# The row shift sent in two portions, and its transposition moved to block 3 of a unit step

## The chip, the core and the metric

The kernel runs on one core of a Trainium2 chip. The metric is the device time of one launch in microseconds (us), the median over executions.

## What is computed

One post-layernorm block on x of 16 batches, 1024 tokens, 256 channels. Attention has 16 heads of 16 dimensions. Each head's softmax gets a bias from the head before it, so the heads of one batch form a chain; batches are independent. Then comes a mixture of 8 experts, one for each token, with a residual and a layernorm behind either half.

```python
for i in range(H):
    q_rot = _apply_rotary(q[:, i], cos, sin)
    k_rot = _apply_rotary(k[:, i], cos, sin)
    att = jnp.einsum('btd,bsd->bts', q_rot, k_rot) * scale
    if cascade_bias is not None:
        att = att + cascade_w[i - 1] * cascade_bias
    att = jnp.where(causal, -jnp.inf, att)
    att = jax.nn.softmax(att, axis=-1)
    out_i = jnp.einsum('bts,bsd->btd', att, v[:, i])
    cascade_bias = jnp.mean(att, axis=1, keepdims=True)
```

## The kernel before, in words

**Units and steps.** A unit is one head of one batch: 256 units, ordered so that four batches (slots 0 to 3) take turns and a slot meets its next head four units later. The program is a long list of steps. Outside attention they only carry side work; inside, step `x_` (0 to 258) has eight blocks `i` = 0 to 7. Unit u goes through three stages in steps u, u + 2 and u + 3:

- Pass A (step u, `fill_a` L625 to L645): TensorE multiplies 128 queries at a time with the keys up to the diagonal, blocks a0 to a7 of changing length. VectorE (`row_max`, L962 to L979) takes the negated row maximum and writes the scores to SBUF, and ScalarE (`exp_a`, L838) exponentiates them with a row sum.
- The shift of a row is minus its maximum minus the logarithm of its row sum. GpSimd works it out at the start of step u + 1 from a first guess of the logarithm (`guess`, from the bits of the row sum, L1294), ScalarE's exp of minus the guess (`egl`, L864) and a series in what is lacking.
- Pass B (step u + 2, `fill_b` L647 to L664): the transposed scores, keys on partitions, with the shift added inside the matmul, so that one exp (`exp_b`, L850) gives final probabilities, and their sum over queries (`col_sum`). Its block b0 is already filled at the end of step u + 1, in block 7 (`FILL_ORDER`, entry `next`). `att_v` (L666 to L690) multiplies the probabilities with the values.

**How shift and bias reach the matmul.** An extra row of the q stack holds the shift against ones in the k stack, an extra row of the k stack the bias against ones in the q stack. Each value is split into three bf16 parts (`three_parts`, L1276 to L1284), one row each. GpSimd writes them as columns of `bits` (bias of unit x_-3 in columns 0 to 23, shift of unit x_-1 in columns 24 to 47). A stage called `rows` sends them once in each step: TensorE transposes `bits` into a side bank (L713), VectorE copies the result to `rowsT` (L1008), SyncE starts two DMAs, shift into q_stack (L1473) and bias into k_stack (L1477). `fill_b` of block b0 waits for the first, `fill_a` of a0 of the next step for the second; both are the next things TensorE has in its queue at the turn of two steps.

**What sets the order of work.** Every engine runs its own queue in program order. In block i TensorE runs `FILL_ORDER[i]` (a4, a5 in block 3; b5, b6 in block 4; a6, a7 in block 5; b7 in block 6; the next b0 in block 7), then `att_v` by `VALUE_ORDER` (in block 4 the products of b2 and b3), then `rows` if it is planned there, then its side stages. VectorE takes `TAKE_ORDER[i]` (row maxima 4 and 5 in block 3, none in block 4, 6 and 7 in block 5), then the side stages of the block, `rows` first. SyncE sends at most one `load_stack` DMA of 128 KB in each block of slots 2 and 3 (L1409 to L1426, the next head's rows), in block 1 of slot 2's steps the four `head_out` DMAs (L1463), and then the side stages, `rows` first.

**The planner** (`timetable`, L212 to L390) places side work: rotating and splitting of q and k for later heads (`qk_a` to `qk_send`, 112 chunks inside the loop), values, projection and layernorm (`f_...`), routing (`r_...`) and the experts' tiles (`t_...`; `t_weights` starts a DMA of 384 KB). It hands out two side banks of PSUM. `rows` goes into the first block from `TURN_AT` on that has a free bank, and holds it for two blocks. A stage that needs a bank for n blocks may have bank 0 only if n fits before `TURN_AT`:

```python
if inside and i >= TURN_AT and not turned:
    free = [b for b in banks if banks[b] <= t]
...
to_turn = (TURN_AT - i) % TB if inside else TB
free = [b for b in banks if banks[b] <= t and (
    b or not inside or s.hold <= (to_turn or TB))]
```

`qk_a` holds a bank for 3 blocks. `qk_turn` on VectorE (L1018, L1019) feeds `qk_sin` on GpSimd (L1337, L1341), then `qk_first` (L1345) splits the result, all in GpSimd's queue ahead of the next step's `guess`.

**GpSimd at the start of a step** (L1286 to L1328): `guess`; the bias (1 operation and 4 for its parts); the shift (maximum minus guess, then, behind `egl`, ten operations of the series, then 4 for its parts), each on 128 x 8 elements and most waiting for the one before through `s_small`.

## Time and profile before

| what | value |
|---|---|
| median of 3 runs | 3963.1 us (3959.21 to 3964.87) |
| the profiled execution, its own time | 3960.96 us |
| its span, first to last instruction | 3959.2 us |
| TensorE matmul busy | 3241.4 us, 82% |
| ScalarE busy | 3138.6 us, 79% |
| VectorE busy | 2635.2 us, 67% |
| GpSimd busy | 2168.3 us, 55% |
| mean granted TensorE clock | 0.948 |
| mean of one matmul of pass A, 99 rows (L644) | 336 ns |
| mean of one matmul of pass B, 102 rows (L661) | 340 ns |

The span is 1.8 us shorter than the time of the execution that it comes from. Attention runs from about 70 us to 3725 us, and behind it stand the last group's projection and experts. Busy shares are means over stretches with different limits, and so the shares of this table don't say what ends a wait.

### The profile page before, as it was taken

The numbers are of one execution on the slowest core, as the hardware profiler recorded it, in microseconds if no ns is written. First come the engines' busy times: TensorE is split into PE (matmuls) and PEld (weight loads), VectorE is DVE, ScalarE is ACT, GpSimd is POOL, SyncE is SP. The second block draws the span as 40 slices with busy tenths as digits, with TensorE's granted clock in tenths as the row PEclk, the third lists the DMA queues.
The fourth block names the chain that finished last, engine by engine and source line by source line (L and its number), as shares of the span: only waits on it lengthen the run. The fifth ranks groups of instructions, "written<-read, shape, count | busy, mean of one in ns | idle before, by whom it ended". The sixth has DMA issues, their size and how long they took to land. (4 is left out here: it accounts for less than half of the span.)

```text
span 3959.2 us, 86418 instructions
## 1 busy us (share of the span) xinstructions
PE 3241.4 (82%) x26666; PEld 1725.1 (44%) x26666; DVE 2635.2 (67%) x7958; ACT 3138.6 (79%) x8899; POOL 2168.3 (55%) x6216
## 2 busy tenths in 40 slices
PE   5788888888888888887888888888888888888755
PEld 3344344434444444443444444444444444444444
DVE  6566566656777676766776766766776766776546
ACT  3799999998878877887878877878877888888534
POOL 5566456645555566665545466665654534554327
PEclk8899999999999999999999999999999999999967
DMA  4332333333342334343334234343442423443355
GB/s 156 78 70 70 69 66 66 70 73 86 102 108 66 95 100 119 102 105 79 87 91 112 68 90 106 78 124 97 98 110 66 105 56 85 104 100 91 89 152 164
DMA packets 218847, 371.32 MB, mean 94 GB/s; under 512 B 45653, under 2 KB 161117, under 8 KB 206288
## 3 DMA queue, kind: packets, MB, share of 16 engines
q1 hardware_dynamic: 201936, 323.72, 33.2%
q0 software_dynamic: 15360, 37.87, 3.6%
q8 instruction: 213, 3.49, 0.4%
q10 hardware_dynamic: 1088, 4.19, 0.3%
q14 instruction: 250, 2.05, 0.2%
HBM read 261.86 MB, written 104.92 MB: 93 GB/s over the span
## 5 line engine op out<-in xcount | busy, mean ns | idle before, releaser
L977 DVE CUSTOM_DVE_ANT_0 att_a<-scores,window 128x128 f32<-128x128 f32 (+7 forms) x2048 | 1494.9, 755 | 964.9 <-PE scores L644 686.4
L838 ACT ACTIVATE att_a<-att_a,neg_max 128x128 f32<-128x128 f32 (+7 forms) x2048 | 1576.7, 770 | 374.9 <-DVE neg_max L977 366.7
L850 ACT ACTIVATE att_t<-scores 128x1024 f32<-128x1024 f32 (+7 forms) x2048 | 1308.8, 639 | 180.4 <-PE scores L663 167.1
L661 PE MATMUL scores<-q_stack,k_stack 102*128 102x512 bf16 (+3 forms) x3072 | 833.0, 340 | 444.9 <-DVE neg_max L977 259.7
L687 PE MATMUL pv<-att_t,v_sb 128*32 128x128 f32 (+1 forms) x13312 | 892.8, 328 | 30.9 <-DVE o_sb L995 20.2
L644 PE MATMUL scores<-k_stack,q_stack 99*128 99x512 bf16 (+3 forms) x3072 | 696.5, 336 | 50.2 <-ACT att_t L850 20.4
L687 PEld LDWEIGHTS pv<-att_t,v_sb 128*32 128x32 f32 x13312 | 472.9, 110 | 463.6 <-issue 231.1
L661 PEld LDWEIGHTS scores<-q_stack,k_stack 102*128 102x128 bf16 x3072 | 243.6, 99 | 921.3 <-DVE neg_max L977 618.8
L663 PE MATMUL scores<-identb,mask 128*128 128x128 bf16 x2048 | 460.6, 225 | 0.0
L850 ACT ACTIVATION_READ_ACCUMULATOR att_t<-scores 128x1 f32 x2048 | 402.1, 196 | 0.0
L838 ACT ACTIVATION_READ_ACCUMULATOR att_a<-att_a,neg_max 128x1 f32 x2048 | 390.2, 191 | 0.0
L1294 POOL TENSOR_SCALAR guess<-row_sum 128x8 f32<-128x8 int32 x256 | 51.8, 202 | 607.8 <-ACT att_a L838 597.8
L644 PEld LDWEIGHTS scores<-k_stack,q_stack 99*128 99x128 bf16 x3072 | 252.1, 100 | 291.6 <-issue 122.7
L1337 POOL TENSOR_TENSOR swapped<-swapped,sine 128x512 f32<-128x512 f32 x120 | 155.0, 1292 | 301.2 <-DVE swapped L1019 301.2
L727 PE MATMUL side<-xT,w_qkv 128*128 128x512 f32 x460 | 258.9, 646 | 26.1 <-DMA xT<-in_xt 22.4
L663 PEld LDWEIGHTS scores<-identb,mask 128*128 128x128 bf16 x2048 | 204.6, 100 | 99.2 <-issue 47.3
L1381 POOL DMA_INDIRECT out<-runner_r,out_id x140 | 145.7, 1041 | 101.7 <-DVE runner_r L1262 52.6
L1374 POOL DMA_INDIRECT runner_r<-x_rows,in_id x140 | 142.2, 1015 | 76.2 <-DVE out_id L1219 36.4
L1345 POOL TENSOR_SCALAR parts<-rotated 128x512 bf16<-128x512 f32 x112 | 168.9, 1509 | 9.1
L813 PE MATMUL side<-runner_r 128*128 128x128 f32 x1040 | 155.8, 296 | 17.6 <-DVE runner_r L1244 6.2
L977 DVE DVE_READ_ACCUMULATOR2_ANT neg_max<- 128x1 f32 x2048 | 168.2, 82 | 0.0
L1341 POOL TENSOR_TENSOR rotated<-swapped,by_cos 128x512 f32<-128x512 f32 x120 | 154.9, 1291 | 17.1
(349 smaller groups left out, 4300.7 us busy)
## 6 DMA issues: line engine op xcount, KB each, us to landing
runner_r<-in_experts SPq DMA_DIRECT2D x140, 384.0 KB, 4.2
qk_parts<-parts SPq DMA_DIRECT2D x128, 384.0 KB, 3.1
q_stack<-qk_parts SPq DMA_DIRECT2D x378, 128.0 KB
k_stack<-qk_parts SPq DMA_DIRECT2D x378, 128.0 KB
xT<-in_xt SPq DMA_DIRECT2D x28, 1024.0 KB, 5.4
head_out<-o_sb SPq DMA_DIRECT2D x252, 64.0 KB, 2.1
x_rows<-finisher_f SPq DMA_DIRECT2D x28, 514.0 KB, 4.1
finisher_f<-head_out SPq DMA_DIRECT2D x56, 256.0 KB, 4.8
```

What stands on the lines that cost most here:

```text
L644: made = engine.matmul(scores[:, c0:c1], qs[0:ROWS_A, i * P:(i + 1) * P], ks[0:ROWS_A, c0 - base:c1 - base], start=True, stop=True)
L661: engine.matmul(scores[:, c0:c1], ks[0:ROWS_B, j * P:(j + 1) * P], qs[0:ROWS_B, j * P + c0 - base:j * P + c1 - base], start=True, stop=True)
L663: engine.matmul(scores[:, base:base + P], mask[:, :], identb[:, :], start=False, stop=True, skip_group_check=True).then_inc(s_b_filled, 1)
L687: made = engine.matmul(dst, lhsT, src, start=(j == 0), stop=(p == TB - 1), skip_group_check=True)
L727: made = engine.matmul(room, w_qkv[:, k, col:col + P], xT[x_room(m)[0]][:, k, c % 2 * WB:(c % 2 + 1) * WB], start=(k == 0), stop=(k == KT ...
L813: made = engine.matmul(room[:, two * P:(two + 1) * P], r.w_gu[:, k, two, :], r.xwT[:, k * P:(k + 1) * P], start=(k == 0), stop=(k == KT - 1))
L838: engine.activation(taken, taken, EXP, scale=-1.0, bias=neg_max[:, n, i:i + 1], accum_out=row_sum[:, n, i:i + 1]).then_inc(s_exp_a, 1)
L850: engine.activation(att_t[:, ring:ring + end - base], scores[:, base:end], EXP, accum_out=col_sum[:, n, j:j + 1]).then_inc(s_exp_b, 1)
L977: engine.tensor_tensor_reduce(out=att_a[:, ring:ring + end - base], in0=scores[:, base:end], in1=window[:, T - (end - base):T], op0=ALU.ad ...
L1337: ev = small(engine.tensor_tensor(crossed, crossed, sine[:, cols], ALU.mult))
L1341: engine.tensor_tensor(rotated[:, b, :], crossed, straight, ALU.add).then_inc(s["qk_sin"], 1)
L1345: engine.tensor_scalar(parts[:, n % NPARTS, 0, :], rotated[:, n % 2, :], SCALE if n // 2 % 2 == 0 else 1.0, None, ALU.mult).then_inc(s["qk ...
```

## The change

The shift is sent in two portions that the matmul adds up: maximum minus guess in three bf16 parts as before, and what the guess lacks (`lack`, the series) in two. So q_stack gets five rows for the shift, not three, `bits` has 64 columns in place of 48, and pass B contracts 104 rows in place of 102. GpSimd splits the guess's part interleaved with the bias ahead of its wait for `egl`; behind that wait stand the series (in another form) and two operations for the parts. `TURN_AT` is 3 in place of 4.

```diff
@@ -63,7 +63,10 @@
     PRODUCTS = 6
     ROWS_QK = PRODUCTS * HD
     ROWS_A = ROWS_QK + NPART
-    ROWS_B = ROWS_A + NPART
+
+    NSHIFT = NPART + 2
+    ROWS_B = ROWS_A + NSHIFT
+    TURNED = (NPART + NSHIFT) * TB
     Q_PARTS = (0, 0, 0, 1, 1, 2)
     K_PARTS = (0, 1, 2, 0, 1, 0)
     SCALE = HD ** -0.5
@@ -79,7 +82,7 @@
     LN2 = 0.6931471805599453
     WB = 512
     STRIP = 32
-    TURN_AT = 4
+    TURN_AT = 3
     QUADS = SLOTS * TB // 4
     BATCH = 2
     NET = 4
@@ -419,14 +422,16 @@
         minus_half = sb("minus_half", [P, 4])
         guess = sb("guess", [P, TB])
         egl = sb("egl", [P, TB])
+        ratio = sb("ratio", [P, TB])
         d_ = sb("d_", [P, TB])
-        shiftv = sb("shiftv", [P, TB])
         square = sb("square", [P, TB])
         poly = sb("poly", [P, 2, TB])
-        rest = sb("rest", [P, TB])
+        lack = sb("lack", [P, TB])
+        shiftv = sb("shiftv", [P, TB])
         biasv = sb("biasv", [P, TB])
-        bits = sb("bits", [P, 2 * NPART * TB], BF16)
-        rowsT = sb("rowsT", [2 * NPART * TB, 2, P], BF16)
+        rest = sb("rest", [P, 2, TB])
+        bits = sb("bits", [P, TURNED], BF16)
+        rowsT = sb("rowsT", [TURNED, 2, P], BF16)
         o_sb = sb("o_sb", [P, 2, SLOTS, 2 * P])
 
         class Columns:
@@ -710,7 +715,7 @@
                             if x_ >= 3:
                                 pe.wait_ge(s_biased, biased_count(x_ - 3))
                             wait_bank(pe, stage.before)
-                            engine.transpose(bank_ap(stage.bank)[0:2 * NPART * TB, 0:P // 2].bitcast(BF16), bits[:, :],
+                            engine.transpose(bank_ap(stage.bank)[0:TURNED, 0:P // 2].bitcast(BF16), bits[:, :],
                                              identb[:, :]).then_inc(s_rows, 1)
                 for stage in st.stages:
                     kind, n = stage.kind, stage.key
@@ -1005,7 +1010,7 @@
                         if 0 <= was < UNITS and coords(was)[1] < NH - 1:
                             hh = head(was) + 1
                             dve.wait_ge(s_bias[hh % 2][was % SLOTS], 16 * (hh // 2 + 1))
-                        engine.tensor_copy(rowsT[:, x_ % 2, :], room[0:2 * NPART * TB, 0:P // 2].bitcast(BF16)).then_inc(
+                        engine.tensor_copy(rowsT[:, x_ % 2, :], room[0:TURNED, 0:P // 2].bitcast(BF16)).then_inc(
                             s_rows_out, 1)
                     elif kind == "qk_turn":
                         cols = slice(n % 2 * WB, (n % 2 + 1) * WB)
@@ -1273,15 +1278,15 @@
                 own[0] += 1
                 return own[0]
 
-            def three_parts(value, first, sem):
-                part = [bits[:, first + i * TB:first + (i + 1) * TB] for i in range(NPART)]
-                ev = small(engine.tensor_copy(part[0], value))
-                pool.wait_ge(s_small, ev)
-                ev = small(engine.tensor_tensor(rest[:, :], value, part[0], ALU.subtract))
-                pool.wait_ge(s_small, ev)
-                ev = small(engine.tensor_copy(part[1], rest[:, :]))
-                pool.wait_ge(s_small, ev)
-                engine.tensor_tensor(part[2], rest[:, :], part[1], ALU.subtract).then_inc(sem, 1)
+            def part(first, i):
+                return bits[:, first + i * TB:first + (i + 1) * TB]
+
+            def two_parts(value, first, k):
+
+                left = rest[:, k, :]
+                yield small(engine.tensor_copy(part(first, 0), value))
+                yield small(engine.tensor_tensor(left, value, part(first, 0), ALU.subtract))
+                yield small(engine.tensor_copy(part(first, 1), left))
 
             for t, st in enumerate(steps):
                 x_, i = st.x, st.i
@@ -1294,38 +1299,58 @@
                         engine.tensor_scalar(guess[:, :], row_sum[:, n, :].bitcast(I32), LN2 / 2 ** 23,
                                              0.0298 - 127 * LN2, ALU.mult, ALU.add).then_inc(s_guess, 1)
                     w = x_ - 3
-                    if 0 <= w < UNITS and coords(w)[1] < NH - 1:
+                    biased = 0 <= w < UNITS and coords(w)[1] < NH - 1
+                    shifted = 0 <= u < UNITS
+                    ev_b = ev_s = 0
+                    pool.wait_ge(s_rows, x_ - 1)
+                    if shifted:
+                        n = u % 2
+                        pool.wait_ge(s_guess, u + 1)
+                        ev_s = small(engine.tensor_tensor(shiftv[:, :], neg_max[:, n, :], guess[:, :], ALU.subtract))
+                    if biased:
                         h = coords(w)[1]
                         pool.wait_ge(s_exp_b, blocks_done(w, TB - 1))
                         pool.wait_ge(s_set_up, CASCADE)
-                        pool.wait_ge(s_rows, x_ - 1)
-                        ev = small(engine.tensor_scalar(biasv[:, :], col_sum[:, w % 2, :], w_cas[:, h:h + 1], None, ALU.mult))
+                        ev_b = small(engine.tensor_scalar(biasv[:, :], col_sum[:, w % 2, :], w_cas[:, h:h + 1], None, ALU.mult))
+
+                    shift_at, bias_at = NPART * TB, 0
+                    of_shift = two_parts(shiftv[:, :], shift_at, 0) if shifted else iter(())
+                    of_bias = two_parts(biasv[:, :], bias_at, 1) if biased else iter(())
+                    for _ in range(3):
+                        if shifted:
+                            pool.wait_ge(s_small, ev_s)
+                            ev_s = next(of_shift)
+                        if biased:
+                            pool.wait_ge(s_small, ev_b)
+                            ev_b = next(of_bias)
+                    if shifted:
+                        pool.wait_ge(s_small, ev_s)
+                        small(engine.tensor_tensor(part(shift_at, 2), rest[:, 0, :], part(shift_at, 1), ALU.subtract))
+                    if biased:
+                        pool.wait_ge(s_small, ev_b)
+                        engine.tensor_tensor(part(bias_at, 2), rest[:, 1, :], part(bias_at, 1), ALU.subtract).then_inc(s_biased, 1)
+                    if shifted:
+
+                        pool.wait_ge(s_eguess, u + 1)
+                        ev = small(engine.tensor_tensor(ratio[:, :], row_sum[:, n, :], egl[:, :], ALU.mult))
                         pool.wait_ge(s_small, ev)
-                        three_parts(biasv[:, :], 0, s_biased)
-                    if 0 <= u < UNITS:
-                        n = u % 2
-                        pool.wait_ge(s_guess, u + 1)
-                        less = small(engine.tensor_tensor(shiftv[:, :], neg_max[:, n, :], guess[:, :], ALU.subtract))
-                        pool.wait_ge(s_eguess, u + 1)
-                        ev = small(engine.tensor_tensor(d_[:, :], row_sum[:, n, :], egl[:, :], ALU.mult))
+                        small(engine.tensor_scalar(poly[:, 0, :], ratio[:, :], -5 / 3, None, ALU.add))
+                        ev = small(engine.tensor_scalar(d_[:, :], ratio[:, :], -1.0, None, ALU.add))
+                        pool.wait_ge(s_small, ev - 1)
+                        ev_p = small(engine.tensor_tensor(poly[:, 1, :], poly[:, 0, :], poly[:, 0, :], ALU.mult))
                         pool.wait_ge(s_small, ev)
-                        ev = small(engine.tensor_scalar(d_[:, :], d_[:, :], -1.0, None, ALU.add))
+                        ev = small(engine.tensor_tensor(square[:, :], d_[:, :], d_[:, :], ALU.mult))
+                        pool.wait_ge(s_small, ev_p)
+                        ev = small(engine.tensor_scalar(poly[:, 0, :], poly[:, 1, :], 1 / 4, 7 / 18, ALU.mult, ALU.add))
                         pool.wait_ge(s_small, ev)
-                        small(engine.tensor_tensor(square[:, :], d_[:, :], d_[:, :], ALU.mult))
-                        small(engine.tensor_scalar(poly[:, 1, :], d_[:, :], 1 / 5, -1 / 4, ALU.mult, ALU.add))
-                        ev = small(engine.tensor_scalar(poly[:, 0, :], d_[:, :], 1 / 3, -1 / 2, ALU.mult, ALU.add))
+                        ev = small(engine.tensor_tensor(square[:, :], square[:, :], poly[:, 0, :], ALU.mult))
                         pool.wait_ge(s_small, ev)
-                        small(engine.tensor_tensor(poly[:, 1, :], poly[:, 1, :], square[:, :], ALU.mult))
-                        ev = small(engine.tensor_tensor(shiftv[:, :], shiftv[:, :], d_[:, :], ALU.subtract))
+                        ev = small(engine.tensor_tensor(lack[:, :], square[:, :], d_[:, :], ALU.subtract))
                         pool.wait_ge(s_small, ev)
-                        ev = small(engine.tensor_tensor(poly[:, 1, :], poly[:, 1, :], poly[:, 0, :], ALU.add))
+                        ev = small(engine.tensor_copy(part(shift_at, NPART), lack[:, :]))
                         pool.wait_ge(s_small, ev)
-                        ev = small(engine.tensor_tensor(poly[:, 1, :], poly[:, 1, :], square[:, :], ALU.mult))
-                        pool.wait_ge(s_small, ev)
-                        ev = small(engine.tensor_tensor(shiftv[:, :], shiftv[:, :], poly[:, 1, :], ALU.subtract))
-                        pool.wait_ge(s_small, ev)
-                        pool.wait_ge(s_rows, x_ - 1)
-                        three_parts(shiftv[:, :], NPART * TB, s_shifted)
+                        engine.tensor_tensor(part(shift_at, NPART + 1), lack[:, :], part(shift_at, NPART),
+                                             ALU.subtract).then_inc(s_shifted, 1)
                 for stage in st.stages:
                     kind, n = stage.kind, stage.key
                     if kind == "qk_sin":
```

## Rows read from the trace of the kernel before

**Rows 1.** Busy time: us, PE PEld DVE ACT POOL, clock, DMA share, GB/s

```profile
105.00:917.00 812.00, 691.97 (x5835) 321.41 (x5837) 488.03 (x1332) 748.34 (x2141) 453.26 (x1460) 0.98 0.30 68
917.00:3725.00 2808.00, 2352.43 (x19777) 1262.81 (x19775) 1949.05 (x5928) 2272.13 (x6482) 1555.88 (x4590) 0.96 0.38 94
```

**Rows 2.** Waits of TensorE, 105 to 917 us (waiter <- releaser: us, times, longest)

```profile
PE scores L661 <- DMA q_stack<-rowsT: 9.0, 10, 2.0
```

**Rows 3.** The same, 917 to 3725 us

```profile
PE scores L661 <- DMA q_stack<-rowsT: 58.7, 25, 6.6
```

**Rows 4.** Timeline of TensorE: first and last of the 12 long waits

```profile
432.80 0.39 PE L661 MATMUL scores<-q_stack,k_stack 102*128 102x512 bf16 x1 [2.02 <-DMA q_stack<-rowsT]
...
3703.74 1.03 PE L661 MATMUL scores<-q_stack,k_stack 102*128 102x512 bf16 x2 [4.92 <-DMA q_stack<-rowsT]
```

**Rows 5.** Timeline, a quiet step from a4 on: start, us, engine line op [idle before]

```profile
861.01 0.20 POOL L1284 TENSOR_TENSOR bits<-rest,bits 128x8 bf16<-128x8 f32 x1
861.04 0.66 PE L644 MATMUL scores<-k_stack,q_stack 99*128 99x384 bf16 x3
...
863.47 0.24 PE L713 MATMUL side<-identb,bits 128*48 128x128 bf16 x1
863.74 0.22 DVE L1008 COPY rowsT<-side 48x128 bf16<-48x128 bf16 x1 [0.88 <-PE side L713]
...
863.99 0.70 SPq L1473 DMA_DIRECT2D q_stack<-rowsT  x1
...
865.98 0.60 PE L661 MATMUL scores<-q_stack,k_stack 102*128 102x512 bf16 x2
```

**Rows 6.** Timeline of a crowded step, slot 2

```profile
3295.26 0.22 DVE L1008 COPY rowsT<-side 48x128 bf16<-48x128 bf16 x1 [0.88 <-PE side L713]
...
3297.40 0.37 SPq L1538 DMA_DIRECT2D runner_r<-in_experts  x1
...
3298.28 0.82 SPq L1473 DMA_DIRECT2D q_stack<-rowsT  x1
...
3304.10 1.04 PE L661 MATMUL scores<-q_stack,k_stack 102*128 102x512 bf16 x2 [6.10 <-DMA q_stack<-rowsT]
```

**Rows 7.** Busy time in and behind that wait, same columns

```profile
3298.00:3304.00 6.00, 0.00 (x0) 0.00 (x0) 0.69 (x2) 0.58 (x2) 2.77 (x9) 0.77 1.09 238
3304.00:3308.00 4.00, 3.52 (x18) 1.37 (x22) 1.50 (x4) 1.98 (x7) 0.78 (x4) 0.50 1.04 206
```

**Rows 8.** Timeline of GpSimd: guess two steps apart, and TensorE between the second two

```profile
233.25 0.20 POOL L1294 TENSOR_SCALAR guess<-row_sum 128x8 f32<-128x8 int32 x1
...
256.88 0.20 POOL L1294 TENSOR_SCALAR guess<-row_sum 128x8 f32<-128x8 int32 x1 [7.09 <-ACT att_a L838]
...
319.42 0.20 POOL L1294 TENSOR_SCALAR guess<-row_sum 128x8 f32<-128x8 int32 x1
...
331.22 0.69 PE L661 MATMUL scores<-q_stack,k_stack 102*128 102x512 bf16 x2 [1.73 <-DMA q_stack<-rowsT]
...
345.63 0.20 POOL L1294 TENSOR_SCALAR guess<-row_sum 128x8 f32<-128x8 int32 x1 [8.20 <-ACT att_a L838]
```

**Rows 9.** Waits of VectorE, 917 to 3725 us

```profile
DVE rowsT L1008 <- PE side L713: 103.9, 139, 2.1
```

**Rows 10.** Waits of ScalarE, 105 to 3725 us

```profile
ACT egl L864 <- POOL guess L1294: 45.7, 47, 5.6
```

**Rows 11.** Timeline of a step with a chunk: a4 and a5, the last part, the rotation

```profile
299.42 0.65 PE L644 MATMUL scores<-k_stack,q_stack 99*128 99x384 bf16 x3
...
300.05 0.20 POOL L1284 TENSOR_TENSOR bits<-rest,bits 128x8 bf16<-128x8 f32 x1
...
302.56 1.27 POOL L1337 TENSOR_TENSOR swapped<-swapped,sine 128x512 f32<-128x512 f32 x1 [1.19 <-DVE swapped L1019]
```

**Rows 12.** Timeline of GpSimd, a step without side work: guess and series

```profile
855.78 0.20 POOL L1294 TENSOR_SCALAR guess<-row_sum 128x8 f32<-128x8 int32 x1 [5.88 <-ACT att_a L838]
...
857.59 0.21 POOL L1310 TENSOR_TENSOR d_<-row_sum,egl 128x8 f32<-128x8 f32 x1
```

## The prediction

> **What bounds the kernel now.** I began with busy time by stretch. In the first stretch, attention with little beside it, ScalarE works 748 of 812 us [rows 1]; the pace there is mostly its own. In the second, 2808 us long, TensorE is busy 84% and ScalarE 81%, so neither is full, and what counts is who waits for whom. The waits of TensorE were read next, since its queue holds both passes. One wait belongs to this change: the multiplication of the next step's b0 (L661) waits for the shift's DMA for 9.0 us in 10 places of the first stretch and 58.7 us in 25 places of the second [rows 2, 3], 67.7 us in all. It is uneven: I went through all 35. Twelve are over 1.8 us, the first 2.02 and the last 4.92 us [rows 4], and eleven of these lie in slot 2's steps; the other 23 sum to 16.1 us.
>
> The timeline says why. In a step without side work the last of GpSimd's parts ends at 861.21, TensorE is through with a4 and a5 at 861.70, and transposes at 863.47, 1.77 us later, because b5, b6 and two products with the values stand between [rows 5]. Then come the copy, the DMA's issue and its 2.0 us, from 863.99 to 865.98, when b0 starts. In such a step the shift arrives just when TensorE wants it. In a crowded step the copy starts at 3295.26, but SyncE reaches the shift only at 3298.28, behind an expert's load among others, and it lands 5.8 us later [rows 6]. TensorE has then stood for 6.10 us, ScalarE worked 0.58 of 6 us, and behind the wait the granted clock is 0.50, the lower level of 1.2 GHz, with b0 at 1.04 us where it took 0.60 in the quiet step [rows 5 to 7].
>
> Does such a wait reach the end? At 331.22 it is 1.73 us. The two steps around it take 345.63 - 319.42 = 26.21 us, the same two steps one turn earlier, without it, 256.88 - 233.25 = 23.63 [rows 8]. So a wait of 1.73 us cost 2.58 us: all of it, and 0.8 us or so that I put down to the clock behind it.
>
> **The change, part by part.** The terms are made against the profiled execution's own time, 3960.96 us (its span is 3959.2); the median of the three runs is 2.1 us above it.
>
> *Transposition at block 3.* It is passed ahead of b5, b6 and the products, so shift and bias leave 1.77 us earlier. Taking from each of the 35 waits what it has, at most 1.8 us, gives 12 x 1.8 + 16.1 = 37.7 us. Where a wait of over 1.2 us goes entirely (five of them by my list) the clock doesn't fall either, 0.8 us each: 4 us. Together -42. Bounds: 0 if everything is eaten by SyncE's queue, and 67.7 plus 16 x 0.8, or -80, if all go. I take the value by 1.8 us since 1.77 is the one shift in time that a row shows. On SyncE the two DMAs of `rows` pass the load of block 4 and whatever block 3 starts; those come some 1.5 us later (two issues of 0.70 to 0.82 us) but are wanted steps later. On TensorE the transposition's 0.24 us fall ahead of b5, where the engine idles for VectorE anyway in the quiet steps. Nothing in the bias's DMA is lost: it rides 0.74 us behind the shift's, as before.
>
> *The copy at block 3 on VectorE.* Before, VectorE waits for TensorE's transposition, 103.9 us in 139 places of the second stretch [rows 9]. Now two row maxima (4 and 5) lie between, and the wait goes. Most of it was free, since row maximum 6 needs a6, which stands behind the transposition too: in the quiet step nothing would be gained, in the crowded one 0.12 of 0.88 us (VectorE was late by one operation of side work). 0.12 / 0.88 x 103.9 = 14 us, with bounds of 0 and 104. I take -14, by the crowded row.
>
> *The rotation, later.* In a step with a chunk the rotation's two operations on VectorE follow row maximum 5, and GpSimd has waited 1.19 us when they end [rows 11]. The copy, 0.22 us [rows 5] and 0.21 less its overlap, now stands ahead of them. So GpSimd's chain of rotation and split ends 0.21 us later and with it the next guess, which ScalarE waits for 47 times [rows 10]: +10 us. Bounds: 0, and 112 chunks in the loop x 0.21 = +24.
>
> *GpSimd's chain.* 21 operations of 0.2 us before (1, 5, 11, 4) and 21 after, so its busy time stays. Before, guess to last part takes 861.21 - 855.78 = 5.43 us, from the first operation behind `egl` 3.62 us [rows 5, 12]. Dependent operations follow at some 0.27 us and independent ones at 0.16 (the rows of the chain, of which two are shown). Interleaved, ten operations ahead of `egl` need about 2.3 us and the ten behind it about 2.5, so about 5.0 us in all, and 2.5 in place of 3.6 where `egl` is late. This must be ready at block 3: a5 ends 0.49 us after the last part in the quiet step [rows 5], at 300.07 and so 0.18 us before it in the step with a chunk [rows 11]. With 0.4 us less that just fits. I take +2 for the steps where TensorE waits for GpSimd; bounds 0 and 112 x 0.18 = +20, as if the chain were no shorter.
>
> *Wider operands.* 104 rows in place of 102, 64 columns in place of 48: 99 rows take 336 ns and 102 rows 340 on average (table of the profile), so 0. The shift's DMA has 40 runs of 256 bytes in place of 24; issue is 0.70 us for either portion of 24 now. If it went by runs it would be +0.5 us an issue, inside the 1.8 us won: 0 to +10, taken as 0.
>
> *The planner.* Bank 0 is lent until block 3 instead of 4, so `qk_a` (3 blocks) can't have it from block 1 on, which it did in 27 of 112 chunks. These start later, in bank 1 or at block 5. Chunks are due four steps or more before their stacks, so I cost it at 0, bounds -10 and +10; the cover is that slack, and if it were gone, a stack's load would wait for its parts.
>
> Sum: -42 - 14 + 10 + 2 = -44, so 3917 us for such an execution and **3919 us** for the median, 1.1% faster.
>
> **A weighing.** In the six microseconds of the crowded wait DMA moves 238 GB/s at a busy share of 1.09 of its engines [rows 7]: the transfers are full, not slow to start. That speaks for a queue in which an earlier start wins only what it is moved past. The Trainium skill (DMA: Bandwidth & Descriptors, section on queues, rings and completion order) says that each DMA engine consumes its descriptors in ring order; by that rule the landing moves only by the bytes that `rows` overtakes. It is the first rival.
>
> **The rivals.**
> 1. *Bytes, not time.* In the crowded steps only the loads passed count: 128 KB at 238 GB/s is 0.55 us, an expert's load 1.6 us more. Of the eleven long waits of the second stretch four have one expert's load in block 3, one has two, two have 1 MB or more of another load, four only the stack's load of block 4: 4 x 2.2 + 3.8 + 4.8 + 4.9 (all of it) + 4 x 0.55 = 24.5 us. The shorter fourteen give some 4 us and the ten of the first stretch 5 us. -33 - 14 + 12 = -35: 3928 us. For it: the busy share above. Against: in the quiet steps the latency is a flat 2.0 us.
> 2. *SyncE is the late one.* In the crowded step it comes 3.0 us after the copy began [rows 6], so an earlier copy changes nothing in the second stretch: -9 - 14 + 12 = -11: 3952 us. Against: there it also skips two issues.
> 3. *Not earlier at all.* `rows` needs a free side bank at block 3. If it slips to block 4 or the parts are late, gains and costs fall together: within 0.2%, some 3963 us. Against: the planner keeps bank 0 free for it.
> 4. *Slower.* VectorE's copy now stands in front of the rotation, behind TensorE's transposition, behind GpSimd's parts. If each chunk step pays not 0.21 but 0.65 us there (0.21 and half of the 0.88 us that the copy waits there [rows 5, 6]), that is +73, the gain on VectorE falls away, and -42 + 73 = +31: 3994 us. It decides from 0.38 us a chunk step on. For it: the last part comes 0.18 us after a5 in a chunk step [rows 11]. Against: VectorE has two row maxima to do before it comes to the copy.
>
> **Chances.** The forecast 0.50, rival 1 0.18, rival 2 0.12, rival 3 0.09, rival 4 0.11. A measurement of this kernel tells 0.2%, 8 us, from no change. Faster by more takes the forecast, rival 1 and most of 2: 0.77. Same: rival 3 and the rest of 2, 0.11. Slower: 0.12. The range of 8 in 10 leaves out rival 4 and the forecast's far end (all waits gone, VectorE's larger gain): 3880 to 3964 us.
>
> **What would show it.** Right: TensorE's wait of L661 for the shift's DMA at 30 us or less in place of 67.7, none over 1.5 us in the first stretch; VectorE's wait for the transposition near 0; ScalarE's wait for the guess up to some 55 us; the transposition right behind a5 with no wait for GpSimd worth naming. Wrong: long waits of slot 2's steps as long as before (rival 2), or TensorE waiting at L713 for GpSimd's parts and the row maxima late behind it (rival 4).

## The result, and the profile after

| | before | after |
|---|---|---|
| median of 8 runs each, us | 3964.64 (3955.67 to 3971.62) | 3831.28 (3825.20 to 3840.83) |
| ratio | 1 | 0.9668, 95% interval [0.9654, 0.9682] |
| span of the profiled execution, us | 3959.2 | 3825.8 |
| mean granted clock | 0.948 | 0.964 |

The change gains 133 us. The forecast was a gain of 44 us, and 3831 us lies below its range, which began at 3880. The direction was right and the size a third of what came.

First the busy time of the whole execution, then the costliest group of TensorE (page of the profile after).

```profile
PE 3190.0 (83%) x26666; PEld 1704.9 (45%) x26666; DVE 2636.6 (69%) x7962; ACT 3116.1 (81%) x8894; POOL 2065.8 (54%) x6216
...
L666 PE MATMUL scores<-q_stack,k_stack 104*128 104x512 bf16 (+3 forms) x3072 | 819.6, 334 | 382.5 <-DVE neg_max L982 193.4
```

The instructions of the engines are as many as before, to within five. TensorE needs 51 us less for the same 26666 matmuls, with 104 rows at 334 ns where 102 rows took 340: two levels of the clock are mixed in these means, and the share of the lower one fell. GpSimd is busy 102 us less for as many operations, because interleaved ones overlap; I had written that its busy time stays.

Busy time by stretch (the columns of [rows 1]; attention ends some 120 us sooner, so the second stretch does too):

```profile
105.00:917.00 812.00, 686.38 (x5939) 327.13 (x5939) 494.51 (x1356) 755.92 (x2179) 441.32 (x1491) 0.99 0.32 70
917.00:3604.00 2687.00, 2313.19 (x19685) 1241.29 (x19684) 1943.73 (x5910) 2244.71 (x6444) 1466.11 (x4559) 0.98 0.40 98
```

The second stretch holds some 27 us less of ScalarE's work than in [rows 1] in 121 us less of time. Counted by the guesses, attention's first 66 steps take 14 us less, attention in all 118 us less (the last guess at 3581.5 in place of 3699.9), and the part behind it 15 us less.

Waits of TensorE for the shift, first stretch and second (against [rows 2, 3]):

```profile
PE scores L666 <- DMA q_stack<-rowsT: 1.7, 4, 1.0
```

```profile
PE scores L666 <- DMA q_stack<-rowsT: 26.3, 16, 3.4
```

Of 67.7 us, 28.0 are left. Four waits of the first stretch and sixteen of the second hold them. VectorE's wait for the transposition in the second stretch (against [rows 9]), and ScalarE's for the guess in both (against [rows 10]):

```profile
DVE rowsT L1013 <- PE side L718: 3.6, 2, 3.2
```

```profile
ACT egl L869 <- POOL guess L1299: 60.3, 60, 5.6
```

A quiet step again (timeline, against [rows 5, 12]). It is the step after the one of those rows; that one, with its guess at 842.17, has the same distances to 0.01 us:

```profile
853.35 0.20 POOL L1299 TENSOR_SCALAR guess<-row_sum 128x8 f32<-128x8 int32 x1 [6.79 <-ACT att_a L843]
...
855.32 0.20 POOL L1335 TENSOR_TENSOR ratio<-row_sum,egl 128x8 f32<-128x8 f32 x1
...
857.55 0.20 POOL L1352 TENSOR_TENSOR bits<-lack,bits 128x8 bf16<-128x8 f32 x1
...
858.61 0.66 PE L649 MATMUL scores<-k_stack,q_stack 99*128 99x384 bf16 x3
...
859.20 0.24 PE L718 MATMUL side<-identb,bits 128*64 128x128 bf16 x1
...
860.35 0.21 DVE L1013 COPY rowsT<-side 64x128 bf16<-64x128 bf16 x1
...
860.58 0.75 SPq L1498 DMA_DIRECT2D q_stack<-rowsT  x1
...
863.39 0.60 PE L666 MATMUL scores<-q_stack,k_stack 104*128 104x512 bf16 x2
```

From the guess to the end of the last part it is 857.75 - 853.35 = 4.40 us, and 2.43 from `ratio` on. The transposition stands right behind a5 and waits for nothing. Note the copy: VectorE takes it only 0.91 us after the transposition ends, because two row maxima stand ahead of it. So the issue comes 7.23 us after the guess in place of 8.21, one microsecond sooner and not 1.77. Over all 256 steps the issue moves 1.4 us nearer to the guess in the middle step and 1.8 us on average. b0 starts 2.81 us behind the issue in place of 1.99. In the step shown the shift lands just then, 2.74 us after its issue, with a head's output and a stack's load sent ahead of it; in the step before this one it lands after 2.08 us and so has 0.7 us to spare. Either step takes 11.18 us in place of 11.30.

### The profile page after: what moved, and what is told of

The parts are those of the page before. It is cut to its first block and busy times, and to the rows that moved or that the text cites. A ratio compares the mean times of both kernels' runs of the same rounds, so it can differ in the third digit from the quotient of the medians.

```text
span 3825.8 us, 86422 instructions
## 1 busy us (share of the span) xinstructions
PE 3190.0 (83%) x26666; PEld 1704.9 (45%) x26666; DVE 2636.6 (69%) x7962; ACT 3116.1 (81%) x8894; POOL 2065.8 (54%) x6216
## 5 line engine op out<-in xcount | busy, mean ns | idle before, releaser
L855 ACT ACTIVATE att_t<-scores 128x1024 f32<-128x1024 f32 (+7 forms) x2048 | 1313.1, 641 | 120.1 <-PE scores L668 114.0
L666 PE MATMUL scores<-q_stack,k_stack 104*128 104x512 bf16 (+3 forms) x3072 | 819.6, 334 | 382.5 <-DVE neg_max L982 193.4
L692 PE MATMUL pv<-att_t,v_sb 128*32 128x128 f32 (+1 forms) x13312 | 882.0, 325 | 39.2 <-DVE o_sb L1000 30.8
L649 PE MATMUL scores<-k_stack,q_stack 99*128 99x512 bf16 (+3 forms) x3072 | 685.6, 332 | 45.1 <-ACT att_t L855 24.2
L666 PEld LDWEIGHTS scores<-q_stack,k_stack 104*128 104x128 bf16 x3072 | 239.8, 98 | 808.5 <-DVE neg_max L982 493.8
L1375 POOL TENSOR_TENSOR parts<-resid,parts 128x512 bf16<-128x512 f32 x112 | 129.9, 1163 | 69.2 <-DVE parts L1040 68.7
```

The lines of the kernel that those rows point to most:

```text
L649: made = engine.matmul(scores[:, c0:c1], qs[0:ROWS_A, i * P:(i + 1) * P], ks[0:ROWS_A, c0 - base:c1 - base], start=True, stop=True)
L666: engine.matmul(scores[:, c0:c1], ks[0:ROWS_B, j * P:(j + 1) * P], qs[0:ROWS_B, j * P + c0 - base:j * P + c1 - base], start=True, stop=True)
L692: made = engine.matmul(dst, lhsT, src, start=(j == 0), stop=(p == TB - 1), skip_group_check=True)
L855: engine.activation(att_t[:, ring:ring + end - base], scores[:, base:end], EXP, accum_out=col_sum[:, n, j:j + 1]).then_inc(s_exp_b, 1)
```

## The experiments

Every ratio is against the kernel before, run beside it on the same chip. Waits are those from 105 to 3580 us of one profiled execution; attention ends at some 3604 us in the changed kernel and at 3725 before, so the slower a kernel is, the more of its waits lie outside. "Shift" is TensorE's wait for the shift's DMA, "stop" VectorE's wait for TensorE ahead of the copy to `rowsT`.

| run | ratio [95%] | median, us | shift, us (times) | stop, us (times) |
|---|---|---|---|---|
| before (profile) | 1 | 3964.64 | 62.6 (33) | 126.6 (161) |
| after (profile) | 0.9668 [0.9654, 0.9682] | 3831.28 | 28.0 (20) | 0.4 (1) |
| e1_turn_alone | 0.9738 [0.9713, 0.9764] | 3861.88 | 20.7 (15) | 1.9 (4) |
| e2_portions_alone | 1.0025 [1.0014, 1.0037] | 3977.09 | 82.0 (70) | 124.4 (159) |
| e3_rows_a_block_later | 0.9957 [0.9936, 0.9979] | 3949.58 | 69.7 (77) | 151.4 (159) |
| e4_dma_a_block_later | 0.9849 [0.9827, 0.9871] | 3903.26 | 63.5 (41) | 0.4 (1) |
| e5_copy_a_block_later | 0.9847 [0.9805, 0.9889] | 3905.00 | 83.9 (77) | 0 |
| e6_five_rows_alone | 1.0031 [1.0011, 1.0050] | 3976.12 | 71.7 (70) | 126.3 (161) |
| e7_three_rows_sent | 0.9649 [0.9613, 0.9685] | 3825.28 | 21.5 (16) | 0.4 (1) |
| e8_copy_behind_rotation | 0.9681 [0.9645, 0.9718] | 3834.61 | 40.2 (55) | 0 |
| e9_stop_put_back | 1.0004 [0.9991, 1.0017] | 3963.52 | 77.9 (104) | 132.1 (114) |
| e10_turn_at_2 | 1.0011 [0.9998, 1.0025] | 3969.52 | 4.6 (3) | 236.8 (222) |
| e11_rows_ahead_of_stack_load | 0.9697 [0.9678, 0.9715] | 3841.16 | 18.9 (10) | 0.4 (1) |
| e12_copy_last_in_block_4 | 0.9947 [0.9932, 0.9962] | 3947.42 | 67.1 (35) | 85.7 (115) |
| e13_chunks_off_bank_0 | 1.0081 [1.0062, 1.0101] | 3998.28 | 59.1 (32) | 129.2 (157) |
| e14_lack_in_one_part | 0.9651 [0.9635, 0.9667] | 3826.35 | 25.6 (20) | 0.4 (1) |
| e15_changed_again | 0.9663 [0.9648, 0.9679] | 3831.66 | 26.1 (19) | 0.4 (1) |

### The two halves alone

The kernel before with the transposition moved and nothing else:

```diff
-    TURN_AT = 4
+    TURN_AT = 3
```

> The kernel of before with TURN_AT = 3 alone: three rows of one portion, GpSimd's old chain. If the earlier transposition and the planner's new placement carry the gain and the two portions only have to be ready in time, this falls by most of it, by 100 us or more of the 133 (ratio under 0.975), with some 5 to 20 us of TensorE waiting at the transposition for GpSimd's last part. If the portions carry it (a shorter chain behind the exp of the guess), TensorE waits at block 3 in many steps and the ratio stays over 0.985.

The changed kernel with the transposition left where it was:

```diff
-    TURN_AT = 3
+    TURN_AT = 4
```

> The changed kernel with TURN_AT = 4: two portions, five rows, transposition and planner as before. If nothing waited for GpSimd's parts before, the shorter chain wins nothing: ratio 1.000 within 0.002. If the shorter chain matters (it frees GpSimd for the rotation and for the next stages), 0.990 to 0.995. If five rows of 256-byte runs cost DMA or SyncE time, over 1.002.

The portions by themselves cost 0.25% and gain nothing. The constant alone gains 2.6%, 28 us short of the whole. What it lacks stands in its waits of TensorE:

```profile
PE side L713 <- POOL bits L1284: 33.6, 57, 2.4
...
PE scores L661 <- DMA q_stack<-rowsT: 20.7, 15, 2.7
```

With the old series the parts are late for block 3 in 57 places; in the changed kernel such waits are 0.8 us in two places. So the portions pay only together with the earlier transposition, as what keeps its input in time.

### Which engine's step earns the time

Each of three kernels is the changed one, with its planner's timetable, but carries `rows` out one block later: on all engines (e3), on SyncE only (e4), on VectorE and SyncE (e5).

```diff
     steps, nth, total, PROLOGUE, TAIL = timetable()
+    for was, now in list(zip(steps, steps[1:]))[::-1]:
+        moved = [s_ for s_ in was.stages if s_.kind == "rows"]
+        if moved:
+            was.stages = [s_ for s_ in was.stages if s_.kind != "rows"]
+            now.stages = moved + now.stages
```

> The changed kernel, planned with TURN_AT = 3, but transposition, copy and both DMAs are carried out in block 4 on every engine, so that the placement of all other side stages is that of the changed kernel and only the rows are late again. If the gain is the rows' being early, this is back near before: ratio 0.99 to 1.00. If it is the new placement of side stages, it keeps the gain: 0.967 to 0.975. In between, the two shares are read off.

```diff
+            due = []
             for t, st in enumerate(steps):
...
+                later = [s_ for s_ in st.stages if s_.kind == "rows"]
+                for stage in due + [s_ for s_ in st.stages if s_.kind != "rows"]:
...
+                due = later
```

> The changed kernel with transposition and copy at block 3, but SyncE starts the two DMAs of the rows only with block 4's stages. If the earlier landing is what wins, it loses most of the gain and TensorE's waits of L666 for the shift's DMA are back near 60 us. If the gain is VectorE's, which no longer stops for the transposition ahead of row maximum 6, it keeps half or more of what e3 loses.

In e5 the same on VectorE's queue and on SyncE's:

```diff
+            due = []
             for t, st in enumerate(steps):
...
+                stages = due + [s_ for s_ in st.stages if s_.kind != "rows"]
+                due = [s_ for s_ in st.stages if s_.kind == "rows"]
+                for stage in stages:
```

> The changed kernel with TensorE's transposition at block 3, but VectorE's copy and SyncE's DMAs in block 4. Between this and the run with the DMAs alone a block later (0.985) lies VectorE's order alone, between this and the run with everything in block 4 (0.996) TensorE's alone. If the gain of 46 us between those two is VectorE's (it no longer stops for the transposition), this run still has it, since the transposition is long done by block 4: 0.985 to 0.988. If it comes from the copy being out of the way of row maximum 6, this is near 0.995.

The ladder from before to after, each step the difference of two ratios times 3965 us:

- before to e2, wider operands and the new chain: +10 us
- e2 to e3, the timetable made for block 3: -27 us
- e3 to e4 or e5, transposition in block 3, so that VectorE's stop is gone, the DMAs still in block 4: -43 us
- e4 to after, the DMAs a block earlier: -72 us

By the intervals of the table each of the last three steps is good to some 10 or 12 us, by e5 the third only to 19.

The third step moves no landing: e5 even waits longer for the shift than e3 (83.9 against 69.7 us), and gains all the same. What falls is ScalarE's wait for the row maxima, from 354.9 to 311.9 us, as much as the time does, while its wait for b-scores rises by 19 us (ScalarE's waits, e3 and then e5):

```profile
ACT att_a L848 <- DVE neg_max L987: 354.9, 435, 10.3
```

```profile
ACT att_a L843 <- DVE neg_max L982: 311.9, 395, 10.3
```

The fourth step moves landings only. TensorE's wait for the shift over the whole execution (e4, then after):

```profile
PE scores L666 <- DMA q_stack<-rowsT: 71.0, 44, 5.7
```

```profile
PE scores L666 <- DMA q_stack<-rowsT: 28.0, 20, 3.4
```

That is 43 us less, and ScalarE's wait for b-scores behind it falls from 166.6 to 114.0. TensorE's own busy time falls by 42 us, from 3231.9 to 3190.0, and the granted clock rises from 0.952 to 0.964. From 105 us to the last guess the lower level of the clock is granted for 226 us in 45 stretches in e4, and for 137 us in 26 after; just ahead of 14 of the 45 and of 3 of the 26 TensorE's longest stop is a wait for the shift. The two together, 43 us of waits and 42 of slower matmuls, cover the 72 us of time, and a little over 10 come back in TensorE's other waits. TensorE never waits for the bias in either of the two.

This is not a price for every wait. e5 waits 21 us more for the shift than e4 (92.1 against 71.0 over the whole) and takes the same time within 19 us, where 1.7 for each would be 36; its copy is out of the rotation's way, and ScalarE's wait for the guess is 13 us less.

### VectorE's stop, put back

e5 with nothing but two waits ahead of the copy, for what the transposition stands behind when it is in block 4 (b6 and the products of b3):

```diff
                         dve.wait_ge(s_rows, x_)
+                        if 0 <= x_ - 2 < UNITS:
+                            dve.wait_ge(s_b_filled, blocks_done(x_ - 2, 6))
+                            dve.wait_ge(s_pv, (x_ - 2) * TB + 4)
```

> The kernel with the copy and the DMAs in block 4 and the transposition in block 3 (0.985), with VectorE's stop put back by hand: ahead of the copy it waits until TensorE has filled b6 and done the products of b2 and b3, as it had to when the transposition stood behind them. If VectorE's stop is what cost the 45 us between 0.996 and 0.985, this is at 0.994 to 0.997. If it is TensorE's own order (the transposition out of the way of b5 to a6), this stays at 0.985.

It costs (1.0004 - 0.9847) x 3965 = 62 us, give or take 17, and takes away all that e5 is ahead of before. VectorE's waits in e9:

```profile
DVE rowsT L1021 <- PE scores L668: 119.1, 97, 2.0
DVE rowsT L1021 <- issue: 30.4, 43, 2.0
...
DVE rowsT L1021 <- PE pv L692: 13.0, 17, 1.6
```

and ScalarE's, back at e3's 354.9:

```profile
ACT att_a L843 <- DVE neg_max L982: 354.5, 449, 10.6
```

TensorE's wait for the shift did not grow (83.9 in e5, 77.9 here). The stop is the cause of the step from e3 to e5. The two waits put back more than was there: with the 30.4 us for which the trace names no releaser the stops are 163 us, against 151 in e3, and e9 takes 19 us more than e3, where I had expected e3's time. So the 43 us are the better figure for the stop. In 87 of these stops, 93 us, side work stands behind the copy ahead of the next row maximum, and none of it starts before the stop ends. The Trainium skill (PSUM — Partial Sum Buffer, section on engine and sequencer instructions) says that VectorE's queue is strictly first in, first out; the trace agrees, with these 93 us.

The same from the other side: the kernel before, with its copy behind the block's other work on VectorE.

```diff
-                for stage in st.stages:
+                for stage in sorted(st.stages, key=lambda s_: s_.kind == "rows"):
```

> The kernel before with one thing changed: in block 4 VectorE does the block's other side stages first and then the copy of the rows, so that it stops for the transposition behind them and not ahead of them. If its stop costs because side work is queued behind it, a part of the 45 to 58 us comes back here without any earlier rows: 0.992 to 0.997. If the stop costs only ahead of row maximum 6, or the later landing eats the gain, 0.998 to 1.004.

The stop falls from 126.6 to 85.7 us and the time by 0.53%, 21 us. So 40.9 us less of stopping gave 21 us, half a microsecond for each, with nothing of the change in the kernel, though the shift leaves later and its wait rises by 4.5 us. Not all of a stop costs. In the kernel before, side work stands behind the copy in 83 of the 161 stops, 61.5 of the 126.6 us, in e3 in 88 of 159, 84.8 of 151.4 us; behind the others only the next row maximum waits. The 43 us of the third step are half of e3's 84.8 too.

### The parts that cost

The kernel before with two rows of zeros more in the shift's portion:

```diff
-    ROWS_B = ROWS_A + NPART
+    NSHIFT = NPART + 2
+    ROWS_B = ROWS_A + NSHIFT
+    TURNED = (NPART + NSHIFT) * TB
...
```

> The kernel before with two further rows that hold zeros: 64 columns transposed, 64 rows copied, five rows sent, 104 rows contracted; GpSimd's chain and TURN_AT = 4 as before. The run with the two portions at TURN_AT = 4 was at 1.0025. If the larger DMA is what costs there, this is at 1.002 to 1.004; if GpSimd's new chain costs, this is at 1.000.

The changed kernel without sending the two rows of `lack`, so that pass B leaves that small factor out:

```diff
     NSHIFT = NPART + 2
-    ROWS_B = ROWS_A + NSHIFT
-    TURNED = (NPART + NSHIFT) * TB
+    ROWS_B = ROWS_A + NPART
+    TURNED = 2 * NPART * TB
+    WIDE = (NPART + NSHIFT) * TB
...
```

> The changed kernel with everything of GpSimd's, but the two rows of what the guess lacks are neither transposed nor sent, so its softmax rows are left unnormalised by that small factor in pass B. It tells what the two more rows cost at TURN_AT = 3: if the landing is still the limit there, 5 to 12 us less than the changed kernel (0.964 to 0.966), if it is hidden now, the same within 3 us (0.966 to 0.968).

The changed kernel with `lack` in one part, four rows:

```diff
-    NSHIFT = NPART + 2
+    NSHIFT = NPART + 1
...
-                        ev = small(engine.tensor_tensor(lack[:, :], square[:, :], d_[:, :], ALU.subtract))
...
+                        engine.tensor_tensor(part(shift_at, NPART), square[:, :], d_[:, :], ALU.subtract).then_inc(s_shifted, 1)
```

> The changed kernel with what the guess lacks in one bf16 part, not two: four rows for the shift, and two operations less on GpSimd behind the exp of the guess; the shift is less exact by that rounding. Two rows less than the changed kernel gave 0.9649. If rows and parts still cost something, this lies between: 3 to 7 us faster than the changed kernel beside it. If not, within 3 us.

The changed kernel once more, on the same chip and against the same runs of before as e14:

> The changed kernel once more, beside the run with the lack in one part, on the same chip: 0.967 of the kernel before. Its only use is the comparison; a difference of 3 us between the two is about what five rounds can tell.

At block 4 the rows cost 12 us (e6: +0.31%, give or take 8), all of the +10 of e2, so nothing is seen of the new chain there. In the first stretch b0 starts 2.12 us behind the issue in e6 in place of 1.99, and the landing itself, by the semaphore's times in the traces, takes 2.08 us in place of 1.85 (middle values). At block 4 the shift arrives just when TensorE wants it, and it is waited for 70 times in place of 33. At block 3 it has time to spare: e7 and e14 are 8 and 5 us faster than the changed kernel, and their intervals overlap with its own (0.9668 and 0.9663 in two series). Whether anything is left there isn't resolved.

The changed kernel with the copy behind the block's rotation on VectorE, the same edit as in e12:

> The changed kernel with VectorE's copy of the rows behind the other side stages of its block, not ahead of them, so the rotation starts 0.2 us earlier and the rows leave later. My prediction charged the copy's place ahead of the rotation with +10 us: then the first 900 us, where rows have time to spare, get 3 to 7 us shorter and ScalarE's waits for the guess fall from 60 to 46 us. If rows are still tight in the later stretch, the whole gets longer, by up to 30 us (0.967 to 0.975).

```profile
PE scores L666 <- DMA q_stack<-rowsT: 40.2, 55, 3.6
```

```profile
ACT egl L869 <- POOL guess L1299: 45.1, 44, 5.3
```

ScalarE's wait for the guess is back at 45 us, so the copy ahead of the rotation is what had raised it to 60, and the shift's wait rises by 12 us in exchange (TensorE's line, then ScalarE's). The time doesn't move by more than the interval of e8, some 15 us either way. The +10 us of my term were there as a wait; as time neither they nor the price of the opposite order can be told from nothing.

### Earlier still, and SyncE's order

```diff
-    TURN_AT = 3
+    TURN_AT = 2
```

> The changed kernel with TURN_AT = 2: transposition behind b3, b4 and two products, one block earlier again. GpSimd's last part comes about at the end of a5 less 0.5 us, so TensorE would wait some 1 to 1.5 us at the transposition in most steps, 100 us and more, and the waits for DMA that are left are 28 us: slower than the changed kernel, 0.975 to 1.00. If it were as fast (0.967), the time would hang on the landing alone and not on TensorE's stand.

All of the gain is lost. Of the wait for the shift 4.6 us are left, but `bits` is needed before it is ready, and VectorE stops in 222 steps (TensorE's wait, then VectorE's). I had expected TensorE's waits for the parts to be 100 us and more, and what came instead is mostly VectorE's stop:

```profile
PE side L718 <- POOL bits L1352: 38.2, 56, 1.1
```

```profile
DVE rowsT L1013 <- PE side L718: 236.8, 222, 9.8
```

The planner's timetable is another one here too, and TensorE waits 25.3 us in seven places for a stack's own load. How the 137 us divide among these, no run tells.

The changed kernel with `rows` ahead of the block's stack load in SyncE's queue (the two DMA blocks moved up, the rest as it was):

```diff
+                for stage in [s_ for s_ in st.stages if s_.kind == "rows"]:
...
                 if x_ is not None:
...
-                for stage in st.stages:
+                for stage in [s_ for s_ in st.stages if s_.kind != "rows"]:
```

> The changed kernel, with SyncE's two DMAs of the rows ahead of the stack's load and of the head's output in their block, so that the shift passes one more 128 KB load. TensorE still waits 28 us for the shift's DMA. If bytes ahead in the queue decide, 0.5 us and more in each long wait goes: 8 to 15 us faster than the changed kernel (0.963 to 0.965). If those waits come from a late copy or from loads of earlier blocks, no change (0.967).

```profile
PE scores L649 <- DMA k_stack<-qk_parts: 26.9, 32, 2.7
...
PE scores L666 <- DMA q_stack<-rowsT: 18.9, 10, 4.1
```

The shift's wait goes from 28.0 to 18.9 us, and a new one of 26.9 us appears for the stack's load that was passed. Where I had expected 8 to 15 us of gain, some 11 us are lost, give or take 9. Passing a load does move the landing, and the load that was passed is not free of charge. The Trainium skill (DMA: Bandwidth & Descriptors, section on queues, rings and completion order) says that a DMA engine takes its descriptors in ring order. The two lines agree with that, the one landing sooner and the other later.

### The planner

The kernel before with chunks kept off bank 0 in block 1, where `TURN_AT = 3` keeps them too:

```diff
-                            b or not inside or s.hold <= (to_turn or TB))]
+                            b or not inside or (s.hold <= (to_turn or TB) and (s.kind != "qk_a" or i != 1)))]
```

> The kernel before, with the planner barred from giving bank 0 to a chunk's first stage in block 1, as TURN_AT = 3 bars it; the rows stay in block 4. The planner's share of the gain was 27 us: TensorE's 16.7 us at the transposition for a bank that the rotation still reads, and 10 us in the tail. If the bank is the cause, that wait is gone here and the ratio is 0.993 to 0.997. If the share came from how all other stages fell, 0.998 to 1.003.

It is 32 us slower, against expectation. The wait that I had suspected, TensorE's for the rotation to leave the bank (16.7 us before), is gone from it, as it is from e3. But everything else is placed anew as well, so the run doesn't say what that wait costs; it says that its absence alone brings no gain. It shows how far placement alone can move the time, 0.8% here. Of the 27 us, some 11 are behind attention: from the last exp of pass B to the first gather of the tail's experts it takes 101.0 us in e2, 99.4 before and 101.1 in e13, 89.4 in e3, 89.2 after and 88.4 in e1, so all three kernels with the new timetable have it. The remaining 16 us lie within attention, where side work is placed otherwise (`qk_turn` stands in block 3 in 71 steps in place of 103) and the bank's wait is gone; no run tells them apart.

## Why the prediction was right and wrong

**The transposition at block 3: right in mechanism, sized too small.** I took 37.7 us of waits away, and 67.8 - 28.0 = 39.8 us went. The forecast of 30 us or less left, none over 1.5 in the first stretch, held (28.0; 1.0). The 1.77 us that I took from one quiet step are 1.0 there and 1.8 on average over all steps, so that it fitted is in part luck. But these waits cost more than themselves: from e4 to after 43 us of waits went with 72 us of time, 1.7 for each, the other part being matmuls at the lower clock. The failed step is that I charged the clock for five waits only, 4 us, though [rows 8] had 2.58 us of time for 1.73 of wait, a ratio of 1.5, and [rows 7] the granted clock at 0.50 for four microseconds behind one. With 1.5 the term would have been 57 us, and what came is the 72.

**VectorE's stop: the step that failed most.** I put 14 us and the runs gave 43, or 62 when somewhat more of a stop is put back. The step was the 0.12 of 0.88: I asked only whether row maximum 6 would be late behind the stop, and read the answer from one crowded step. What counts is what VectorE's queue holds behind the stop. In 83 of the 161 stops before, side work stood behind it, 61.5 us of them, and that work then ran in front of the next row maxima. The upper bound, 104 us, held it; the value was read from the wrong waiter. The forecast that the wait would go held (5.2 us over the whole).

**The planner: put at 0 +/- 10, and it was -27.** The cover that I named, chunks due four steps early, held: no stack waits for its parts. I had no row for what a new placement does to everything else, and e13 shows that it can be +32 as well. This is the term that I could not have sized from the rows; its bounds were too narrow.

**Wider operands: put at 0, bounds 0 to +10.** They cost 12 us at block 4. At block 3, where the shift leaves 1 to 1.8 us sooner, 5 to 8 us may be left, which the runs don't resolve. The reason that I gave for hiding it was right. The page's means of 336 and 340 ns said nothing on it, since the cost was in the landing and not in the matmul.

**GpSimd's chain: right, but for its busy time.** It takes 4.40 us in place of the 5.0 forecast, 2.43 in place of 2.5 behind `egl`, and TensorE waits for it 0.8 us; that its busy time would stay was wrong (102 us less). Having the parts in time is worth 28 us, give or take 12, by e1, which I had not separated: I compared the move with its parts in time against before, and never asked what the move alone would give.

**The rotation, later: a wait without a price.** ScalarE's wait rose by 15 us, more than I had written (up to some 55, it is 60), and e8 shows no gain from undoing it, within its interval.

Summed by the ladder: -72 - 43 - 27 + 10 = -132, where I had -42 - 14 + 0 + 12.

**The rivals.** The first, bytes and not time, and the second, SyncE late, both have a part in what is left: SyncE starts the shift's DMA over 1 us behind the copy's start in 8 of 256 steps before and in 11 after. The longest wait, 3.38 us before 2948.57, shows it (timeline after):

```profile
2938.95 3.23 SPq L1545 DMA_DIRECT2D finisher_f<-head_out  x2
...
2939.27 0.24 PE L718 MATMUL side<-identb,bits 128*64 128x128 bf16 x1
...
2940.56 0.21 DVE L1013 COPY rowsT<-side 64x128 bf16<-64x128 bf16 x1
...
2943.22 0.37 SPq L1550 DMA_DIRECT2D finisher_f<-in_x  x1
2943.63 0.50 SPq L1448 DMA_DIRECT2D k_stack<-qk_parts  x1
2944.18 0.75 SPq L1498 DMA_DIRECT2D q_stack<-rowsT  x1
...
2948.57 0.60 PE L666 MATMUL scores<-q_stack,k_stack 104*128 104x512 bf16 x2 [3.38 <-DMA q_stack<-rowsT]
```

The copy is done at 2940.77 and SyncE reaches the shift only at 2944.18, behind two loads for the projection, one of x and one of a stack; the landing then takes 4.4 us in place of 2.1. Had SyncE been late throughout, the long waits would have stayed as they were; in the second stretch they are 16 in place of 25 and 3.4 us at most in place of 6.6, and e4 to after gives 72 us for SyncE's DMAs alone. The third, that `rows` slips to block 4, didn't happen: the quiet step has it right behind a5. The fourth, the copy in front of the rotation, is refuted by e8: with the copy behind it the time is the same within 15 us, where 73 us should have gone.

## What to carry to other kernels

When an instruction is moved up on one engine, read what the next engine does while it waits for it: an in-order engine that stops for a late producer also delays the work queued behind the stop. Count the stops that have such work behind them, not only those that the next consumer feels; here a microsecond of those was worth half a microsecond (e3 to e5, e12). Price a wait of TensorE with what follows it, the lower clock included, by comparing a step with the wait to one without. The ratio is a guide and no constant: 1.5 and 1.7 here, while from e4 to e5 the wait grew by 21 us and the time by nothing that the interval shows. Give the placement by a planner a range from a run or two with a neutral edit of it, since here such an edit alone moved the time by 0.8%.

## What was not expected of the hardware

- 43 us less of TensorE's waits for a DMA went with 72 us less of time. TensorE's busy time for the same matmuls fell by 42 us with them, and the granted clock rose from 0.952 to 0.964.
- A shift of 40 runs of 256 bytes, SBUF to SBUF, takes 0.75 us to issue and lands 2.08 us behind the start of its issue, 24 runs took 0.70 and 1.85 us (middle values of the first stretch, e6 and before). b0 starts 0.13 us later by it. I had allowed 0.5 us.
- GpSimd's operations on 128 x 8 elements overlap when neighbours don't depend on each other: with as many instructions its busy time fell from 2168.3 to 2065.8 us.
